# A six-layer decoder kernel: the order of its opening, ScalarE's share of the feature statistics, and where a key table is turned

## The chip, the cores and the metric

The kernel runs on one core of a Trainium2 chip. The metric is device time in microseconds, from one launch; a profiled execution gives the trace.

## What is computed

The input x has 128 sequences of 64 positions with 128 features, 8192 rows in all. Six blocks are added to it one after the other, each on a layer-normed x: a quantised grouped attention, a cross attention with an entangled query, a product-key memory, a causal attention with linear slopes, a cross attention with bounded logits, and a mixture of eight experts. The change touches what stands before the first block and what stands before the memory. The lines of the reference that these need:

```python
def weight_quant(w):                      # first attention
    scale = 1.0 / jnp.clip(jnp.mean(jnp.abs(w)), 1e-05, None)
    return jnp.clip(jnp.round(w * scale), -1, 1) / scale
...
entangled = jnp.tanh(jnp.einsum('bsd,ed->bse', jnp.concatenate([q, k], axis=-1), We) + be)   # first cross attention
...
x = inputs.reshape(b * n, d)              # memory, on the layer-normed x
mu = jnp.mean(x, axis=0)
var = jnp.mean(jnp.square(x - mu), axis=0)
xn = (x - mu) * jax.lax.rsqrt(var + BN_EPS) * gamma + beta
q = (xn @ w_q.T).reshape(b, n, 2, h, kd).transpose(2, 0, 1, 3, 4)
sim = jnp.einsum('pbnhd,hkpd->pbnhk', q, keys)
```

So the memory needs the mean and the variance of each feature over all 8192 rows before its first row can be scored.

## The kernel before

The rows are held in SBUF as 64 tiles of 128 rows (`xs`). Every engine has its own program, written out by hand, and they meet in semaphores. `staggered` runs a list of steps over the tiles (or over the 16 groups of four tiles), each step with a lag of its own, some iterations unrolled and the rest in a loop. Between stages VectorE counts up `phase`, and the other engines wait for their value of it.

**Opening.** SyncE loads x in four parts and then 37 blocks of weights and constants, all on the semaphore `loaded`. VectorE takes the row statistics of x while they come. Then it sums the absolute weights of the four quantised matrices (L1293) and signals `quantised`; TensorE multiplies these columns by ones to add up over partitions (L867, `sums_done`), and VectorE quantises the matrices with the result (L1298 to L1312). TensorE also folds weights (L869 to L876): the entangling matrix with the query and key matrices, their biases, and the 16 blocks of `w_q` with the keys into `Mk`, a matrix of 128x512. One small product, L873, uses the first columns of `Mk` as a scratch that VectorE filled. ScalarE copies the folds out of PSUM (L589 to L592, `folds_ready`). VectorE scales some weights, casts two mask matrices to bfloat16 (L1317, L1318), waits for the folds, copies blocks that hold ones into both buffers of the values (`blank_values`, L1332), spreads bias columns (L1337) and works out the row moments (`row_moments`, from L1349) and the factors of the quantised rows. Then the first attention starts.

**Feature statistics.** Before the memory, for each group of four tiles: VectorE normalises the four tiles into one of two buffers (`normed_groups`, L1405), TensorE transposes them into one of two PSUM banks (`transposed`, L884), ScalarE copies the bank into `xT_all` (`keep_xT`, L736), and VectorE takes the statistics of the 512 columns two groups later (`feature_stats`, L1599). Behind the last group VectorE puts the statistics together (L1602), ScalarE takes a square root (L596, `deviations(7, 1)`), VectorE makes the scale and the bias of each feature and starts the phase `memory`.

**Memory.** ScalarE first turns the key table `kin` into `KI` (L743, one activation with a strided read, `keys_turned`), then scales and shifts one tile after the other (`normed`, L747) for TensorE's scores (L1121). TensorE waits for the tables and for `keys_turned` before its first score. Each tile then goes through VectorE, ScalarE and GpSimd.

Of the kernel before, what the change touches and what calls it, by code (L numbers as in the profile page):

```python
# [7 lines left out]
P = 128  # L8
# [11 lines left out]
NKEY = 32  # L20
BLOCK = 32
PH = 8
# [3 lines left out]
GROUP = 4  # L26
# [81 lines left out]
def build(nc, x, ctxT, ctx, mask, consts, rows, cols, wq0, wk0, wv0, wo0, xWq, xWk, xWvT, xWeT, wqk, keysT, key_inT,  # L108
# [3 lines left out]
    with ExitStack() as es:  # L112
# [248 lines left out]
        keys_in = [sem("ctx_keys0_in"), sem("ctx_keys1_in")]  # L361
        ones_ready, sums_done, quantised, folds_done, folds_ready, bound_ready = (
# [54 lines left out]
        PROJ = dict(out0=0, attn1=NG, cross1=NG + NT)  # L417
        XSCALE = float(P) ** -0.5
# [71 lines left out]
        def _(pool):  # L490
            pool.memset(ones[:, :], 1.0).then_inc(ones_ready, 1)

# [92 lines left out]
        def _(act):  # L585
            act.wait_ge(loaded, 16 * N_LOADS)
            act.activation(sc[:, 2:3], sc[:, 1:2], ACT.Exp).then_inc(bound_ready, 1)
            act.wait_ge(folds_done, 1)
# [144 lines left out]

            def keep_xT(T):
                act.wait_ge(aT_raw, T.now(NORM["bn"]))
                act.activation(xT_g[:, T.t], psAg[T.u], ACT.Copy).then_inc(aT_ready, 1)  # L736
            staggered(nc, act, NG, [(1, keep_xT)])
# [4 lines left out]
            act.wait_ge(tables, 16 * (1 + P // NKEY))  # L742
            act.activation(KI.rearrange("p (j i) -> p i j", j=NKEY), kin.rearrange("p (i j) -> p i j", j=NKEY), ACT.Copy).then_inc(keys_turned, 1)  # L743
# [118 lines left out]
        def _(pe):  # L862

            pe.wait_ge(loaded, 16 * N_LOADS)
            pe.wait_ge(ones_ready, 1)
            pe.wait_ge(quantised, 1)
            pe.matmul(bank(3, 0, 4), ones[:, :], sc[:, 4:8], start=True, stop=True).then_inc(sums_done, 1)  # L867

# [4 lines left out]
            pe.matmul(bank(5, 0, 1), Mk[:, 0:P], sc[:, 31:32], start=True, stop=True)  # L873

            for n in range(2 * PH):
                ins = pe.matmul(bank(1, n * NKEY, NKEY), rqk[:, n, :], rkey[:, n, :], start=True, stop=True)  # L876
            ins.then_inc(folds_done, 1)

            def transposed(base, banks):
# [230 lines left out]
            staggered(nc, pe, NG, [(1, transposed(NORM["bn"], psAg))])  # L1110
# [148 lines left out]
        def _(dve):  # L1259
# [57 lines left out]
            dve.tensor_copy(maskq_b[:, :], C("mask_q"))  # L1317
            dve.tensor_copy(maskk_b[:, :, :].rearrange("p g c -> p (g c)"), C("mask_k"))  # L1318
# [23 lines left out]
            blank_values("vones_pairs")  # L1342
# [58 lines left out]
            def normed_groups(base):  # L1401
# [536 lines left out]
```

## Time and profile before

| | |
|---|---|
| time, median of 3 runs | 2658.8 us |
| lowest and highest | 2653.73 and 2671.69 us |
| profiled execution | 2659.77 us, of which the span 2658.0 us |
| mean granted clock of TensorE | 0.938 of full speed |
| TensorE busy | 2379.5 us (90% of the span) |
| VectorE busy | 2112.2 us (79%) |
| ScalarE busy | 1949.4 us (73%) |
| GpSimd busy | 775.0 us (29%) |

Times in the trace count from the start of the span. PE is TensorE's matmul, PEld its weight load, DVE is VectorE, ACT is ScalarE, POOL is GpSimd. L12 is line 12 of the kernel. Of the span, 0 to 59 is the opening, 576 to 610 are the feature statistics, 610 to 1320 is the memory.

### The profile page before, as it was taken

To read this page: it belongs to the slowest core of one execution; us is meant where nothing else is said; L and a number is where in the kernel's file an instruction comes from. 1 tells how busy PE (TensorE), PEld (TensorE's weight loads), DVE (VectorE), ACT (ScalarE), POOL (GpSimd) and SP (SyncE) were. 2 spreads that over 40 slices of the span, in tenths; PEclk is the share of its full clock that TensorE was granted. 3 is DMA by queue.
4 is the path that set the end of the run, shared out by engine and by line. 5 is a ranking of instruction groups with operands and counts; after the bars stand their busy time and mean duration, and the time that the engine had idled before them with its cause. 6 is when DMAs were issued, how large, how long until landed. Compare 5 with 4: busy or idle time off the path is not lost.

```text
span 2658.0 us, 95278 instructions
## 1 busy us (share of the span) xinstructions
PE 2379.5 (90%) x35020; PEld 1880.5 (71%) x35020; DVE 2112.2 (79%) x5477; ACT 1949.4 (73%) x3624; POOL 775.0 (29%) x917
## 2 busy tenths in 40 slices
PE   2999963876899999999989999899889999999999
PEld 1666642554788888888857766566868888888887
DVE  6777789687799999999767777688677777777776
ACT  1788863546799999999657777688667777777776
POOL 0455520004466666666433333111030000000000
PEclk9999985876799999999989999899689999999999
DMA  5000000000000000000020000111011111111111
GB/s 181 1 0 0 0 16 0 1 0 2 2 0 0 0 0 0 0 0 0 2 65 0 0 0 0 35 43 43 7 48 53 52 56 52 56 52 56 52 56 44
DMA packets 56803, 64.77 MB, mean 24 GB/s; under 512 B 7696, under 2 KB 35088, under 8 KB 56592
## 3 DMA queue, kind: packets, MB, share of 16 engines
q1 hardware_dynamic: 56720, 63.65, 7.8%
q8 instruction: 53, 0.87, 0.1%
q14 instruction: 30, 0.25, 0.0%
HBM read 59.17 MB, written 4.46 MB: 24 GB/s over the span
## 4 chain that ended last, share of the span: by engine, by line
PE 70%; DVE 16%; issue 10%; DVEq 1%; ACT 1%; POOL 0%; DMA 0%; ACTq 0%; POOLq 0%; SPq 0%
PE ps L957 5%; PE ps L1000 5%; PE ps L985 5%; PE ps L1228 4%; PE ps L1230 4%; PE ps L1206 4%; PE ps L1229 4%; PE ps L1208 4%; PE ps L1207 4%; PE ps L1013 3%; PE ps L972 3%; DVE work L1677 2%; PE ps L1126 2%; DVE work L1678 2%; DVE work L1684 2%
## 5 line engine op out<-in xcount | busy, mean ns | idle before, releaser
L501 POOL TENSOR_TENSOR work<-work,consts_sb 128x1024 f32<-128x1024 f32 x128 | 246.2, 1924 | 442.8 <-ACT work L625 404.1
L1138 PE MATMUL ps<-work 32*32 32x32 f32 x16384 | 250.1, 224 | 46.7 <-DVE work L1632 30.4
L1138 PEld LDWEIGHTS ps<-work 32*32 32x32 f32 x16384 | 242.8, 145 | 61.1 <-issue 61.1
L1812 DVE TENSOR_TENSOR h_low<-consts_sb,h_up 128x1024 fp32r<-128x1024 f32 x128 | 158.4, 1238 | 110.8 <-ACT h_up L849 110.7
L1433 DVE TENSOR_REDUCE work<-ps 128x8 f32<-128x512 f32 x256 | 169.9, 686 | 88.2 <-PE ps L957 82.3
L1206 PE MATMUL ps<-a_low,w_up 128*128 128x512 f32 x512 | 203.0, 397 | 0.9 <-DVE a_low L1787 0.9
L1228 PE MATMUL ps<-h_low,d_up 128*128 128x512 f32 x512 | 199.6, 390 | 2.0 <-DVE h_low L1812 2.0
L1208 PE MATMUL ps<-a_up,w_low 128*128 128x512 f32 x512 | 200.4, 391 | 0.0
L1207 PE MATMUL ps<-a_up,w_up 128*128 128x512 f32 x512 | 200.2, 391 | 0.0
L1812 DVE TENSOR_TENSOR h_low<-small_w,h_up 128x1024 fp32r<-128x1024 f32 x128 | 158.9, 1241 | 51.7 <-ACT h_up L849 51.7
L1230 PE MATMUL ps<-h_up,d_low 128*128 128x512 f32 x512 | 199.3, 389 | 0.0
L1229 PE MATMUL ps<-h_up,d_up 128*128 128x512 f32 x512 | 199.2, 389 | 0.0
L768 ACT ACTIVATE work<-work 128x128 f32<-128x128 f32 x512 | 163.3, 494 | 13.3 <-issue 13.3
L849 ACT ACTIVATE h_up<-small_w 128x1024 fp32r<-128x1024 f32 x128 | 135.8, 1061 | 49.6 <-PE ps L1230 49.6
L849 ACT ACTIVATE h_up<-consts_sb 128x1024 fp32r<-128x1024 f32 x128 | 135.8, 1061 | 48.8 <-PE ps L1230 48.8
L1443 DVE TENSOR_TENSOR work<-ps,work 128x512 f32<-128x512 f32 x256 | 169.2, 682 | 0.2 <-issue 0.2
L842 ACT ACTIVATE consts_sb<-ps 128x1024 f32<-128x1024 f32 x128 | 131.8, 1030 | 45.0 <-PE ps L1208 44.3
L985 PE MATMUL ps<-consts_sb,work 128*128 128x128 f32 x1024 | 161.8, 282 | 0.3 <-ACT work L608 0.2
L778 ACT ACTIVATE ps<-work 128x128 f32<-128x128 f32 x512 | 153.6, 356 | 10.0 <-POOL work L547 6.9
L644 ACT ACTIVATE work<-ps 64x128 f32<-64x128 f32 x256 | 72.6, 284 | 115.1 <-PE ps L938 78.7
L842 ACT ACTIVATE small_w<-ps 128x1024 f32<-128x1024 f32 x128 | 131.8, 1030 | 30.4 <-PE ps L1208 30.4
L1126 PEld LDWEIGHTS ps<-big,work 128*128 128x128 f32 x1024 | 127.6, 196 | 30.9 <-issue 30.9
(270 smaller groups left out, 6359.7 us busy)
## 6 DMA issues: line engine op xcount, KB each, us to landing
gates_spread<-gate_rows SPq DMA_DIRECT2D x128, 256.0 KB, 3.1
ctxT_all<-in_ctxT SPq DMA_DIRECT2D x1, 4096.0 KB, 12.8
work<-in_ctx SPq DMA_DIRECT2D x64, 64.0 KB, 1.8
work<-in_ctxT SPq DMA_DIRECT2D x64, 64.0 KB, 1.8
out<-x_all SPq DMA_DIRECT2D x16, 256.0 KB, 3.5
big<-in_up SPq DMA_DIRECT2D x1, 2048.0 KB, 8.5
consts_sb<-in_consts SPq DMA_DIRECT2D x1, 936.0 KB
w<-in_key_inT SPq DMA_DIRECT2D x1, 512.0 KB, 3.7
```

The lines of the kernel that those rows point to most:

```text
L501: pool.tensor_tensor(KX[:, u].rearrange("p b (h k) -> p b h k", h=PER_SET), KC[:, u].unsqueeze(2).to_broadcast([P, 2, PER_SET, SEQ]), own_ ...
L842: act.activation(hid[n], psU[n], ACT.Gelu_apprx_tanh).then_inc(hid_ready, 1)
L849: act.activation(h_up[:, n], hid[n], ACT.Copy).then_inc(h_up_ready, 1)
L985: ins = pe.transpose(psPT[:, half, n * P:n * P + P], PQ[:, T.u, i * P:i * P + P], ident)
L1138: ins = pe.matmul(psW[rows, n // 16, :, n % 16], XT[rows, T.u, :, n], YT[rows, T.u, :, n], start=True, stop=True)
L1206: pe.matmul(to, upper, a_low[:, u, :], start=True, stop=False)
L1207: pe.matmul(to, upper, a_up[:, u, :], start=False, stop=False)
L1208: ins = pe.matmul(to, lower, a_up[:, u, :], start=False, stop=True)
L1228: pe.matmul(psD[e % 2], d_up[:, e, at, :], h_low[:, k % RING, c, :], start=first and c == 0, stop=False)
L1229: pe.matmul(psD[e % 2], d_up[:, e, at, :], h_up[:, k % RING, c, :], start=False, stop=False)
L1230: ins = pe.matmul(psD[e % 2], d_low[:, e, at, :], h_up[:, k % RING, c, :], start=False, stop=last and c == 1)
L1812: dve.tensor_tensor(h_low[:, n], hid[n], h_up[:, n].bitcast(F32), ALU.subtract).then_inc(h_split, 1)
```

## The change

In the opening, TensorE does the folds first, as soon as the loads are in, and the sums over partitions and the small product L873 after them; the mask casts go from VectorE to ScalarE; the copies of the blocks of ones go from VectorE to GpSimd. Two semaphores tell VectorE that they are done. In the feature statistics, VectorE normalises two of the four tiles of a group and ScalarE the other two, as an activation with the row's deviation as scale and the negative scaled mean as bias; VectorE works out that bias once for all rows ahead of the phase; TensorE waits for both halves. ScalarE turns the key table behind its last copy and ahead of the square root of this stage, no longer behind the phase `memory`.

```diff
@@ gpsimd
+            pool.wait_ge(loaded, 16 * N_LOADS)
+            for u in range(2):
+                ins = pool.tensor_copy(VB[:, u, :], C("vones_pairs"))
+            ins.then_inc(blanks_ready, 1)
@@ scalar, opening
             act.activation(sc[:, 2:3], sc[:, 1:2], ACT.Exp).then_inc(bound_ready, 1)
+            act.activation(maskq_b[:, :], C("mask_q"), ACT.Copy)
+            act.activation(maskk_b[:, :, :].rearrange("p g c -> p (g c)"), C("mask_k"), ACT.Copy).then_inc(masks_ready, 1)
             act.wait_ge(folds_done, 1)
@@ scalar, feature statistics (ROWS_BESIDE = 2)
+            act.wait_ge(phase, PHASE["bn"])
+
+            def normed_beside(T):
+                need(act, aT_raw, T.before(2, NORM["bn"]))
+                for t in range(GROUP - ROWS_BESIDE, GROUP):
+                    ins = act.activation(xng[:, T.u, t, :], xs_g[:, T.t, t, :], ACT.Identity, scale=rs_g[:, T.t, t:t + 1],
+                                         bias=group_cols(less_mean_q[:, :])[:, T.t, t:t + 1])
+                ins.then_inc(xn_beside, 1)
+
             def keep_xT(T):
                 act.wait_ge(aT_raw, T.now(NORM["bn"]))
                 act.activation(xT_g[:, T.t], psAg[T.u], ACT.Copy).then_inc(aT_ready, 1)
-            staggered(nc, act, NG, [(1, keep_xT)])
-            deviations(7, 1)
-
-
-            act.wait_ge(phase, PHASE["memory"])
+            staggered(nc, act, NG, [(0, normed_beside), (1, keep_xT)])
             act.wait_ge(tables, 16 * (1 + P // NKEY))
             act.activation(KI.rearrange("p (j i) -> p i j", j=NKEY), kin.rearrange("p (i j) -> p i j", j=NKEY), ACT.Copy).then_inc(keys_turned, 1)
+            deviations(7, 1)
+
+
+            act.wait_ge(phase, PHASE["memory"])
@@ tensor, opening
             pe.wait_ge(loaded, 16 * N_LOADS)
-            pe.wait_ge(ones_ready, 1)
-            pe.wait_ge(quantised, 1)
-            pe.matmul(bank(3, 0, 4), ones[:, :], sc[:, 4:8], start=True, stop=True).then_inc(sums_done, 1)
-
             pe.matmul(bank(0, 0), raw[:, RWQ, :], raw[:, RWE1, :], start=True, stop=True)
             pe.matmul(bank(0, P), raw[:, RWK, :], raw[:, RWE2, :], start=True, stop=True)
             pe.matmul(bank(4, 0, 1), raw[:, RWE1, :], K("xbq"), start=True, stop=False)
             pe.matmul(bank(4, 0, 1), raw[:, RWE2, :], K("xbk"), start=False, stop=True)
-            pe.matmul(bank(5, 0, 1), Mk[:, 0:P], sc[:, 31:32], start=True, stop=True)
-
             for n in range(2 * PH):
-                ins = pe.matmul(bank(1, n * NKEY, NKEY), rqk[:, n, :], rkey[:, n, :], start=True, stop=True)
-            ins.then_inc(folds_done, 1)
+                pe.matmul(bank(1, n * NKEY, NKEY), rqk[:, n, :], rkey[:, n, :], start=True, stop=True)
+            pe.wait_ge(ones_ready, 1)
+            pe.wait_ge(quantised, 1)
+            pe.matmul(bank(3, 0, 4), ones[:, :], sc[:, 4:8], start=True, stop=True).then_inc(sums_done, 1)
+            pe.matmul(bank(5, 0, 1), Mk[:, 0:P], sc[:, 31:32], start=True, stop=True).then_inc(folds_done, 1)
@@ tensor, transposed(base, banks, beside=None), called with xn_beside in the feature statistics
                     pe.wait_ge(xn_ready, T.now(base))
+                    if beside is not None:
+                        pe.wait_ge(beside, T.now())
@@ vector, opening
-            dve.tensor_copy(maskq_b[:, :], C("mask_q"))
-            dve.tensor_copy(maskk_b[:, :, :].rearrange("p g c -> p (g c)"), C("mask_k"))
...
-            blank_values("vones_pairs")
+            dve.wait_ge(masks_ready, 1)
+            dve.wait_ge(blanks_ready, 1)
@@ vector, feature statistics
             rsqrt(rs[:, :], var)
+            dve.scalar_tensor_tensor(out=less_mean_q[:, :], in0=mv[:, 0, :], scalar=-1.0, in1=rs[:, :], op0=ALU.mult, op1=ALU.mult)
+            dve.drain()
             dve.sem_inc(phase, 1)
...
-            staggered(nc, dve, NG, [(0, normed_groups(NORM["bn"])), (2, feature_stats)])
+            staggered(nc, dve, NG, [(0, normed_groups(NORM["bn"], GROUP - ROWS_BESIDE)), (2, feature_stats)])
```

## Rows read from the trace of the kernel before

**Rows 1.** The timeline of the opening: start, duration, engine, line, operation, idle before.
```profile
35.37 0.20 ACT L587 ACTIVATE scalars<-scalars 128x1 f32<-128x1 f32 x1 [33.37 <-DMA small_w<-in_wout]
...
39.89 0.56 PE L867 MATMUL ps<-scalars,ones 128*128 128x4 f32 x2 [39.89 <-DVEq L1294]
...
40.49 0.35 DVE L1298 TENSOR_SCALAR scalars<-ps 128x1 f32<-128x1 f32 x4 [0.77 <-PE ps L867]
...
42.44 7.01 PE L876 MATMUL ps<-work 128*128 128x32 f32 x32
...
44.89 0.22 DVE L1317 CAST mask_q_bf<-consts_sb 128x128 bf16<-128x128 f32 x1
...
49.49 0.16 DVE L1320 TENSOR_TENSOR scalars<-ps,cols_sb 128x1 f32<-128x1 f32 x1 [3.79 <-PE ps L876]
...
50.62 0.06 DVE L1341 MEMSET scalars<- 128x1 f32 x1 [0.47 <-ACT Mk L592]
...
51.07 0.14 DVE L1337 COPY bq<-cols_sb 64x1 f32<-64x1 f32 x1
...
51.57 0.27 DVE L1349 TENSOR_TENSOR mv<-st_all 128x64 f32<-128x64 f32 x1
```

**Rows 2.** The timeline of the first attention, two operations over 1024 columns.
```profile
61.92 1.90 POOL L501 TENSOR_TENSOR work<-work,consts_sb 128x1024 f32<-128x1024 f32 x1 [60.99 <-ACT work L625]
...
71.31 1.06 ACT L608 ACTIVATE work<-work 128x1024 f32<-128x1024 f32 x1
```

**Rows 3.** The timeline of the feature statistics, one group.
```profile
589.69 1.10 DVE L1405 TENSOR_SCALAR work<-x_all,mv,rstd 128x128 f32 x4
590.71 0.68 DVE L1599 BATCH_NORM_STATS2 bn_stats_all<-big  x1
...
590.93 1.11 PE L884 MATMUL ps<-consts_sb,work 128*128 128x128 f32 x4 [0.51 <-DVE work L1405]
...
592.17 0.60 ACT L736 ACTIVATE big<-ps 128x512 f32 x1 [1.03 <-PE ps L884]
```

**Rows 4.** The same timeline, the first group and what follows the last.
```profile
579.24 2.14 DVE L1405 TENSOR_SCALAR work<-x_all,mv,rstd 128x128 f32<-128x128 f32 x8
...
602.64 1.10 DVE L1405 TENSOR_SCALAR work<-x_all,mv,rstd 128x128 f32 x4
...
604.95 0.60 ACT L736 ACTIVATE big<-ps 128x512 f32<-128x512 f32 x1 [0.85 <-PE ps L884]
...
607.29 0.20 ACT L596 ACTIVATE t<-t 128x1 f32<-128x1 f32 x1 [1.74 <-DVE t L1265]
...
608.45 1.94 ACT L743 ACTIVATE work<-w 128x1024 f32<-128x1024 f32 x1 [0.96 <-DVEq L1611]
610.19 0.84 ACT L747 ACTIVATE work<-big,scalars 128x128 f32<-128x128 f32 x2
```

**Rows 5.** Timelines of the first attention and of the routing, prices of single operations.
```profile
58.12 0.22 DVE L1389 SCALAR_TENSOR_TENSOR less_mean_q<-mv,quant_scale 128x64 f32<-128x64 f32 x1
58.41 0.88 ACT L656 ACTIVATE work<-x_all,less_mean_q,quant_scale 128x128 f32<-128x128 f32 x2 [2.79 <-DVEq L1390]
...
1888.21 0.60 ACT L831 ACTIVATE ctxT_all<-ps 128x512 f32<-128x512 f32 x1 [3.41 <-PE ps L884]
1888.71 0.59 ACT L832 ACTIVATE work<-ps 128x512 f32<-128x512 f32 x1
```

**Rows 6.** ScalarE's timeline in the memory stage, the normalised tile of three iterations.
```profile
649.38 0.46 ACT L747 ACTIVATE work<-big,scalars 128x128 f32<-128x128 f32 x1
...
741.64 0.47 ACT L747 ACTIVATE work<-big,scalars 128x128 f32 x1
...
783.81 0.48 ACT L747 ACTIVATE work<-big,scalars 128x128 f32 x1
```

**Rows 7.** Stretches: length, PE, PEld, DVE, ACT, POOL busy (instructions), granted clock, DMA.
```profile
580.00:607.00 27.00, 17.68 (x64) 11.47 (x64) 26.01 (x79) 9.56 (x16) 0.00 (x0) 0.50 0.00 0
...
700.00:720.00 20.00, 15.36 (x328) 13.65 (x326) 13.47 (x65) 13.07 (x32) 7.25 (x10) 0.83 0.01 2
```

More of the change, by code:

```diff
@@ L361, in build @@
         keys_in = [sem("ctx_keys0_in"), sem("ctx_keys1_in")]
+        masks_ready, blanks_ready = sem("masks_ready"), sem("blanks_ready")
+        xn_beside = sem("xn_beside_ready")
         ones_ready, sums_done, quantised, folds_done, folds_ready, bound_ready = (
@@ L417, in build @@
         PROJ = dict(out0=0, attn1=NG, cross1=NG + NT)
+        ROWS_BESIDE = 2
         XSCALE = float(P) ** -0.5
@@ L736, in keep_xT @@
                 act.activation(xT_g[:, T.t], psAg[T.u], ACT.Copy).then_inc(aT_ready, 1)
-            staggered(nc, act, NG, [(1, keep_xT)])
+            staggered(nc, act, NG, [(0, normed_beside), (1, keep_xT)])
+            act.wait_ge(tables, 16 * (1 + P // NKEY))
+            act.activation(KI.rearrange("p (j i) -> p i j", j=NKEY), kin.rearrange("p (i j) -> p i j", j=NKEY), ACT.Copy).then_inc(keys_turned, 1)
             deviations(7, 1)
             act.wait_ge(phase, PHASE["memory"])
-            act.wait_ge(tables, 16 * (1 + P // NKEY))
-            act.activation(KI.rearrange("p (j i) -> p i j", j=NKEY), kin.rearrange("p (i j) -> p i j", j=NKEY), ACT.Copy).then_inc(keys_turned, 1)
             def normed(T):
@@ L872, in _, with transposed @@
             pe.matmul(bank(4, 0, 1), raw[:, RWE2, :], K("xbk"), start=False, stop=True)
-            pe.matmul(bank(5, 0, 1), Mk[:, 0:P], sc[:, 31:32], start=True, stop=True)
             for n in range(2 * PH):
-                ins = pe.matmul(bank(1, n * NKEY, NKEY), rqk[:, n, :], rkey[:, n, :], start=True, stop=True)
-            ins.then_inc(folds_done, 1)
-            def transposed(base, banks):
+                pe.matmul(bank(1, n * NKEY, NKEY), rqk[:, n, :], rkey[:, n, :], start=True, stop=True)
[3 more added lines that the diff above has]
+            pe.matmul(bank(5, 0, 1), Mk[:, 0:P], sc[:, 31:32], start=True, stop=True).then_inc(folds_done, 1)
+            def transposed(base, banks, beside=None):
                 def seg(T):
                     pe.wait_ge(xn_ready, T.now(base))
+                    if beside is not None:
+                        pe.wait_ge(beside, T.now())
                     need(pe, aT_ready, T.before(len(banks), base))
@@ L1109, in _ @@
             pe.wait_ge(phase, PHASE["bn"])
-            staggered(nc, pe, NG, [(1, transposed(NORM["bn"], psAg))])
+            staggered(nc, pe, NG, [(1, transposed(NORM["bn"], psAg, xn_beside))])
             pe.wait_ge(phase, PHASE["memory"])
@@ L1399, in quantised_rows, with normed_groups @@
                 dve.tensor_tensor(xn[:, u, :], xn[:, u, :], tile_col(s_in[:, 1, :], T).to_broadcast([P, P]), ALU.mult).then_inc(xn_ready, 1)
-            def normed_groups(base):
+            def normed_groups(base, tiles=GROUP):
                 def seg(T):
                     need(dve, aT_raw, T.before(2, base))
-                    for t in range(GROUP):
+                    for t in range(tiles):
                         ins = dve.tensor_scalar(xng[:, T.u, t, :], xs_g[:, T.t, t, :], mean_g[:, T.t, t:t + 1], rs_g[:, T.t, t:t + 1],
```

## The prediction

> **What bounds the kernel now.** I read the share of each engine first, then the chain of waits of the two stretches that the diff touches, and then their timelines. TensorE carries most of the kernel (the table above), but both edits lie in places where it does not. In the opening the reader is to see two chains crossing at TensorE. All loads are in at 35.37, when ScalarE starts its first instruction behind them, yet TensorE stands until 39.89, because its first instruction (the sums, L867) waits for VectorE's sums of absolute weights; the folds follow and end at 42.44 + 7.01 = 49.45 [rows 1]. VectorE, which got its sums at 40.49, is through with quantising at 44.89, does the two mask casts, and then waits for the folds until 49.49 [rows 1]. So the end of the folds, not VectorE, sets the opening: behind them ScalarE copies them out, VectorE goes on at 50.62, copies two blocks of ones, spreads bias columns from 51.07 and starts the row moments at 51.57 [rows 1]. The moments themselves and all that follows them are unchanged, so what counts is when L1349 starts.
>
> In the feature statistics VectorE sets the pace: four normalised tiles from 589.69, the statistics of an earlier group at 590.71, and (602.64 - 589.69) / 8 = 1.62 us a group [rows 3, 4]. TensorE's four transposes take 1.11 of it and ScalarE's copy 0.60 [rows 3]. Behind the last group the chain is serial: last copy at 604.95, square root at 607.29, then the turned key table (L743) for 1.94 on ScalarE, with the first normalised tile of the memory stage queued behind it at 610.19 [rows 4].
>
> **Opening, part by part.** The folds now start at the end of the loads. The way from the end of the sums (39.89 + 0.56 = 40.45) to the end of the folds is 9.0 [rows 1], in which the small product L873 is one of the two-pass instructions; the rest takes about 8.6, and with a first instruction from a cold start some 8.9. From 35.45 they end at 44.3. The sums, ready long before on VectorE's side, now wait behind them: they take the 0.56 that they take now, and VectorE starts L1298 at 44.9 where it started at 40.49 [rows 1]. That is the price of the new order: 4.4 us of quantising (40.49 to 44.89, [rows 1]), which ran under the folds, now stand behind them, so VectorE reaches L1320 at 49.3. By then the folds are copied out: L873 ends 0.45 after the sums, at 45.3, ScalarE's four copies fit between 49.49 and 50.62 now [rows 1], so they are done by 46.4. From L1320 to VectorE's wait for them are 0.66 (49.49 to 50.62 less the 0.47 that L1341 stood), and of the 0.95 from 50.62 to 51.57 the copies of ones go, 0.39 from the end of the memset to 51.07: 0.56 remain [rows 1]. Moments start at 49.3 + 0.66 + 0.05 + 0.56 = 50.6 in place of 51.57: **1.0 us gained**. The mask casts save nothing beyond this, since they ran in VectorE's wait; were they still there, the new order would pay their 0.8 us.
>
> What hides the moved work: the casts on ScalarE are 128x128 and 128x1024 elements; an activation of 128x1024 takes 1.06 [rows 2], both together at most 2.1, done by 38 where ScalarE waits until 45.3. The two copies of ones on GpSimd, 128x288 each, cannot cost more than its 128x1024 product, 1.90 [rows 2]: at most 3.8, done by 39.3, needed at 50. If GpSimd or ScalarE slowed VectorE there, its sums of absolute weights have 4.4 us of room before TensorE asks for them. The unknown is the start of the folds: TensorE has never started behind the loads in this trace. If it starts at once and at the present pace I get 1.0; every microsecond that it starts later goes straight against it. As bounds I take 0.3 (folds 0.7 late) and 1.4 (no cost for the cold start, and the sums' 0.56 partly under the last fold).
>
> **Feature statistics.** VectorE drops two of four normalisations: four come at 1.02 from start to start of the next operation, 0.255 each [rows 3], so its group takes 1.62 - 0.51 = 1.11. ScalarE gains two activations of 128x128 with a scale and a bias column for each. The row to price them is L656, the same form: two in 0.88, and one alone is 0.49, so 0.39 from start to start [rows 5]. Its copy of 128x512 out of PSUM holds the engine for 0.50 before the next starts (1888.21 to 1888.71, [rows 5]). ScalarE's work is thus 2 x 0.39 + 0.50 = 1.28 a group, more than VectorE's 1.11 and TensorE's 1.11. ScalarE becomes the bound, and a loop goes through TensorE: the copy of a group cannot start before its transposes, which cannot start before ScalarE's second half is written. From the start of that half: 0.39 + 0.49 until it is written, 0.14 until TensorE starts (589.69 + 1.10 to 590.93) and 1.24 until the copy starts (590.93 to 592.17) [rows 3], together 2.26; ScalarE itself would come to that copy after 2 x 1.28 - 0.50 = 2.06. So it stands 0.2 there, and two groups take 2.26 + 0.50 = 2.76: **1.38 a group**, with ends of 1.11 (VectorE's floor) and 1.62 (nothing gained).
>
> From the timeline of before: VectorE starts its first group at 579.24 [rows 4]. The new product for the negative scaled mean and its drain put 0.3 in front (its like in the opening, L1389, starts at 58.12, and ScalarE behind it at 58.41 [rows 5]), so ScalarE starts at 579.6. The first copy needs 0.88 + 0.1 + 1.2 and starts at 581.75; the third group starts at 582.25, the last, 13 groups on, at 600.2, and its copy 2.26 later at 602.45, where it is 604.95 now [rows 4]: **2.5 us gained**, between a loss of 0.3 (1.62 a group and the extra product) and a gain of 5.5 (1.11). VectorE's own half and its statistics (0.60) wait for ScalarE, and nobody waits for them but the last group.
>
> **The key table** goes ahead of the square root on ScalarE. It starts 0.50 behind the last copy's start and holds the engine for 1.94, less 0.2 that the next activation overlaps (608.45 + 1.94 against 610.19, [rows 4]): free 2.24 to 2.44 after the copy's start. The square root is due 607.29 - 604.95 = 2.34 after it [rows 4]. So the table fits under the last statistics, with at most 0.1 of delay, and the first normalised tile starts where L743 starts now: 1.74 less 0.05, **1.7 us gained** (bounds 1.5 and 1.74). Its loads were issued a stage earlier, so the wait that moves with it is met; behind it on ScalarE only the square root is queued.
>
> **The sum**: 1.0 + 2.5 + 1.7 = 5.2 us. The profiled execution took 2659.77 (span 2658.0), so 2654.6; it lies 1 us above the median of the three runs, 2658.8, from which the same sum gives 2653.6. I say **2654**.
>
> **Rivals.** *ScalarE is a worse place than its rows say.* If the activations did not overlap in this mix, two groups would take 2 x 0.49 + 0.14 + 1.24 + 0.60 = 2.96, or 1.48 a group, and with register work in the loop up to 1.6; the gain of the stage falls to 1.2 or to nothing, and the time to 2656 to 2657. For it: the forms of L656 run singly in most of the trace; against it: its pair does overlap [rows 5]. A rule stands on this side. The Trainium skill, "ScalarE: Activation LUTs", section "Rules for kernel authors", says to give adds and multiplies to VectorE and not to ScalarE. The rows agree on the single price, 0.39 against 0.255 [rows 3, 5], but the stage is bound by the sum on one engine; if the rule held for the stage, the time would be this rival's.
>
> *The clock settles sooner.* Through the whole statistics stage the granted clock is 0.50, the lower level, 1.2 GHz, and it is mixed (0.83) as late as 700 to 720 in the memory stage [rows 7]. The tiles of the memory stage then cost more than they need: from 649.38 to 741.64 seven tiles take 92.3, where four later ones take (783.81 - 741.64) / 4 = 10.54 each [rows 6]. That is 92.3 - 73.8 = 18.4 us lost while the level goes up and down. The three runs of one kernel lie 18 us apart, just as much. If half of this is saved, the time is 2654 - 9 = 2645; all of it gives 2636.
>
> *Slower: the clock settles later.* The same place with the other sign. A tile of that stretch costs 92.3 / 7 = 13.2, or 2.6 more than a settled one [rows 6]. The change is undone when the mixed stretch lasts two tiles longer (5.2 / 2.6); with four or five more the time is 2660 to 2666. For it: the edits move the start of the stage by 5 us and leave TensorE's light work in front of it as it is; against it: nothing in them adds idle time inside the memory stage. The Trainium skill, "TensorE: Matmul & The Clock Gate", Part 1, says that when the clock rises varies between runs of one kernel. No row here shows two runs; by that sentence either sign is luck and not an effect of the edits.
>
> *The change does not do what it says in the opening.* If TensorE starts the folds over a microsecond later than the loads, or the sums wait longer than 0.6 behind them, the quantising chain eats the gain: 1.0 becomes nothing, the time 2655 to 2656. For it: quantising does move from under the folds to behind them.
>
> **How the numbers follow.** Forecast as summed: 0.54, with its own range 2650 to 2658 from the bounds above. ScalarE worse: 0.13. Clock sooner: 0.14. Clock later: 0.14. Opening without gain: 0.05. Leaving out the outer half of both clock cases gives the range, 2642 to 2666. One per cent is 26.6 us, about what a measurement of this kernel can tell from no change: faster needs 2632, more than the sum and the whole 18.4 together (23.6), so 0.03; slower needs 2685, 12 more tiles of mixed clock, so 0.03; within it 0.94.
>
> **What would show it.** L876 starting near 37.4 and L867 after 44; L1298 some 4.4 later and L1349 near 50.6. L736 and L1599 at 1.38 a group, ScalarE without idle time but a short wait for TensorE, VectorE with gaps before its statistics. L743 before the square root and the first L747 about 0.1 behind the last product of the scaling. Wrong would be: a group at 1.5 or above, L1349 not before 51.5, or seven tiles behind the third of the memory stage far from 92 us.

## The result, and the profile after

The changed kernel took 2651.36 us (median of 20 runs, 2645.54 to 2655.1), the kernel before 2661.06 (20 runs, 2653.73 to 2671.69): a ratio of 0.9963, 95% interval 0.9954 to 0.9972, which is 9.7 us (7.4 to 12.2). Measured once more, beside the last three kernels below, the same two gave 0.9976 (0.9963 to 0.9988), 6.4 us (3.2 to 9.8). The ratio and its interval are worked out from all runs of both kernels, so a ratio need not be the quotient of the medians (in this second measurement they lie 8.0 us apart). The forecast of 2654 was for 5.2 us. The profiled execution took 2654.87 (span 2653.1), at the same mean granted clock as before, 0.938.

The timeline of the opening of the changed kernel answers to [rows 1]:

```profile
35.76 0.80 PE L884 MATMUL ps<-work 128*128 128x128 f32 x2 [35.76 <-DMA small_w<-in_wout]
35.77 0.79 POOL L498 COPY work<-consts_sb 128x288 f32<-128x288 f32 x2 [34.84 <-DMA small_w<-in_wout]
...
36.05 1.04 ACT L597 ACTIVATE mask_k_bf<-consts_sb 128x1024 bf16<-128x1024 f32 x1
...
37.49 7.01 PE L889 MATMUL ps<-work 128*128 128x32 f32 x32
...
44.32 0.57 PE L892 MATMUL ps<-scalars,ones 128*128 128x4 f32 x2
...
44.92 0.35 DVE L1316 TENSOR_SCALAR scalars<-ps 128x1 f32<-128x1 f32 x4 [4.94 <-PE ps L892]
45.35 0.28 ACT L599 ACTIVATE small_w<-ps 128x128 f32<-128x128 f32 x1 [8.26 <-PE ps L893]
...
49.32 0.15 DVE L1336 TENSOR_TENSOR scalars<-ps,cols_sb 128x1 f32<-128x1 f32 x1
...
50.15 0.15 DVE L1353 COPY bq<-cols_sb 64x1 f32<-64x1 f32 x1
...
50.66 0.27 DVE L1366 TENSOR_TENSOR mv<-st_all 128x64 f32<-128x64 f32 x1
```

TensorE now starts with the end of the loads, the key folds at 37.49 in place of 42.44. VectorE stands 4.94 for the sums, then has the 4.4 of quantising in front of it; everything else is done long before it is asked for. The row moments start at 50.66 in place of 51.57: 0.91 earlier, although the loads ended 0.37 later in this execution.

The feature statistics, two groups from the middle, then what follows the last one; they answer to [rows 3, 4]:

```profile
585.42 0.87 ACT L749 ACTIVATE work<-x_all,less_mean_q,rstd 128x128 f32 x2
585.87 0.69 DVE L1618 BATCH_NORM_STATS2 bn_stats_all<-big  x1 [0.22 <-issue]
586.19 0.58 ACT L755 ACTIVATE big<-ps 128x512 f32 x1
...
586.56 2.21 PE L902 MATMUL ps<-consts_sb,work 128*128 128x128 f32 x8 [0.64 <-ACT work L749]
586.67 0.87 ACT L749 ACTIVATE work<-x_all,less_mean_q,rstd 128x128 f32 x2
...
587.83 0.60 ACT L755 ACTIVATE big<-ps 128x512 f32 x1 [0.29 <-PE ps L902]
...
599.01 0.60 ACT L755 ACTIVATE big<-ps 128x512 f32<-128x512 f32 x1 [0.74 <-PE ps L902]
599.50 1.93 ACT L758 ACTIVATE work<-w 128x1024 f32<-128x1024 f32 x1
...
601.35 0.20 ACT L606 ACTIVATE t<-t 128x1 f32<-128x1 f32 x1
...
602.51 0.88 ACT L766 ACTIVATE work<-big,scalars 128x128 f32<-128x128 f32 x2 [0.96 <-DVEq L1630]
```

The pattern has two groups in it: one copy waits for TensorE (0.29), the next does not. Eight groups, from the ScalarE half that starts at 583.81 to the one at 595.30, take 11.49, or 1.44 each, against 1.62. The key table runs from 599.50, and the square root starts 2.34 behind the last copy, exactly as before (604.95 to 607.29): nothing was pushed aside. The first normalised tile starts at 602.51 in place of 610.19.

Between the two, the row that was missed. Five marks per kernel, before and after: first row moments 51.57 and 50.66; second 377.58 and 373.91; those of the statistics stage 576.61 and 572.82; first normalised tile 610.19 and 602.51; moments behind the memory stage 1335.66 and 1326.75. The differences are 0.91, 3.67, 3.79, 7.68 and 8.91. So the first attention, which the diff does not touch, gave 2.76 (326.01 became 323.25). All 64 instances of its scaling by a column on VectorE, before and after (shortest, median and longest, in ns):

```profile
L1399 DVE TENSOR_TENSOR work<-work,quant_scale x64: 291/293/1957, 59.3 to 359.2; 128x128 f32<-128x128 f32 x64
```

```profile
L1416 DVE TENSOR_TENSOR work<-work,quant_scale x64: 291/293/294, 58.4 to 355.5; 128x128 f32<-128x128 f32 x64
```

One of the 64 took 1957 ns. The timeline of the kernel before at that place:

```profile
85.70 0.69 DVE L1443 TENSOR_TENSOR work<-ps,work 128x512 f32<-128x512 f32 x1 [0.22 <-issue]
...
86.47 1.90 POOL L501 TENSOR_TENSOR work<-work,consts_sb 128x1024 f32<-128x1024 f32 x1 [2.34 <-ACT work L625]
86.56 1.96 DVE L1399 TENSOR_TENSOR work<-work,quant_scale 128x128 f32<-128x128 f32 x1
...
88.57 0.33 PE L896 MATMUL ps<-consts_sb,work 128*128 128x128 f32 x1 [0.83 <-DVE work L1399]
```

VectorE stood 0.22 for nothing that the profile shows, and its scaling came 0.09 behind GpSimd's product of 128x1024 instead of ahead of it, and ended 0.15 behind it. In the changed kernel the same scaling starts at 85.45, 0.48 ahead of the product at 85.93. Two things make up the 0.57 between: the scaling follows the one before it by 5.11 (81.45 to 86.56) where it takes 4.73 in the changed kernel (80.72 to 85.45), and the product comes 0.19 sooner behind its own predecessor (81.81 to 86.47 against 81.08 to 85.93). The Trainium skill, "SBUF — State Buffer", section "SBUF: two separate sides", says that a VectorE operation with two inputs from SBUF and a GpSimd operation that reads SBUF share one pair of ports, and that whichever starts first holds it for its whole instruction. The trace agrees: 1.96 beside 1.90, against 0.29 alone. TensorE then stood 0.83, and in the stretches that follow its granted clock fell (the last figure but two):

```profile
88.00:90.00 2.00, 1.37 (x15) 0.97 (x15) 1.85 (x5) 0.49 (x3) 0.83 (x2) 1.00 0.00 0
90.00:92.00 2.00, 2.00 (x40) 1.85 (x39) 1.58 (x4) 1.30 (x5) 0.00 (x0) 0.88 0.00 0
92.00:94.00 2.00, 2.00 (x10) 1.16 (x13) 1.08 (x5) 1.56 (x4) 1.03 (x1) 0.50 0.00 0
```

Its 64x512 matmuls went from a median of 600 ns (those from 81.6 to 87.1) to 1063 ns for the one tile at 93.2. In the changed kernel there is no such stand, no long scaling, and the clock reads 1.00 from 60 to 104.

The sixth and the tenth of the 64 scalings, before and after, enclose the place:

```profile
81.45 0.29 DVE L1399 TENSOR_TENSOR work<-work,quant_scale 128x128 f32<-128x128 f32 x1
...
103.59 0.29 DVE L1399 TENSOR_TENSOR work<-work,quant_scale 128x128 f32<-128x128 f32 x1
```

```profile
80.72 0.29 DVE L1416 TENSOR_TENSOR work<-work,quant_scale 128x128 f32<-128x128 f32 x1
...
99.90 0.29 DVE L1416 TENSOR_TENSOR work<-work,quant_scale 128x128 f32<-128x128 f32 x1
```

Between the two lie 22.14 before and 19.18 after. Outside them the two executions keep step: the sixth starts 29.88 and 30.06 behind the first row moments, and from the tenth to the second row moments it is 273.99 and 274.01. So the difference is made there: 2.96, less the 0.18 by which the sixth tile came sooner before.

### The profile page after: what moved, and what is told of

Its sections match the earlier page's. It is cut to its first block, busy times and chain, and to the rows that moved or that the text cites. A ratio compares the mean times of both kernels' runs of the same rounds, so it can differ in the third digit from the quotient of the medians.

```text
span 2653.1 us, 95300 instructions
## 1 busy us (share of the span) xinstructions
PE 2381.4 (90%) x35020; PEld 1882.0 (71%) x35020; DVE 2103.0 (79%) x5442; ACT 1962.1 (74%) x3658; POOL 775.9 (29%) x919
## 4 chain that ended last, share of the span: by engine, by line
PE 71%; DVE 15%; issue 9%; ACT 2%; SPq 1%; DVEq 1%; POOL 0%; ACTq 0%; DMA 0%; POOLq 0%
PE ps L975 5%; PE ps L1018 5%; PE ps L1003 5%; PE ps L1246 4%; PE ps L1248 4%; PE ps L1224 4%; PE ps L1247 4%; PE ps L1226 4%; PE ps L1225 4%; PE ps L990 3%; PE ps L1031 3%; DVE work L1696 2%; PE ps L1144 2%; DVE work L1697 2%; DVE work L1703 2%
```

## The experiments

Theories A, B and C are told in the first of the texts on record. The later ones use two more names. *Theory D*: the 2.8 us are the price of that one collision, stand, long scaling, fall of the clock. *Theory S*: what removed the collision is that VectorE has a shorter program in the opening, not the order on TensorE. The rival to both is luck of one execution. Kernels 1 to 4, 5 to 8 and 9 to 12 each ran on one chip with shared runs of the kernel before.

| kernel | median | before | ratio (95%) | first moments | first attention |
|---|---|---|---|---|---|
| before (shown) | 2661.06 | | | 51.57 | 326.01, collision |
| changed | 2651.36 | 2661.06 | 0.9963 (0.9954-0.9972) | 50.66 | 323.25 |
| 1 opening alone | 2655.12 | 2659.07 | 0.9992 (0.998-1.0004) | 50.38 | 322.10 |
| 2 halves alone | 2655.41 | 2659.07 | 0.999 (0.9981-0.9999) | 51.73 | 325.51, collision |
| 3 key table alone | 2657.12 | 2659.07 | 0.9988 (0.9978-0.9998) | 51.71 | 325.92, collision |
| 4 sums between folds | 2650.15 | 2659.07 | 0.9969 (0.9958-0.998) | 47.50 | 322.17 |
| 5 GpSimd waits | 2655.28 | 2657.79 | 0.9986 (0.9977-0.9994) | 51.76 | 323.31 |
| 6 old order | 2651.47 | 2657.79 | 0.9968 (0.9954-0.9982) | 51.33 | 322.28 |
| 7 order alone | 2658.56 | 2657.79 | 1.0 (0.9989-1.0011) | 51.90 | 329.48, collision |
| 8 later copy | 2651.61 | 2657.79 | 0.9976 (0.9965-0.9987) | 50.70 | 323.11 |
| 9 changed, again | 2649.43 | 2657.44 | 0.9976 (0.9963-0.9988) | 50.37 | 322.30 |
| 10 padded | 2651.8 | 2657.44 | 0.9977 (0.9968-0.9986) | 50.42 | 322.00 |
| 11 sums between, again | 2648.1 | 2657.44 | 0.9967 (0.9954-0.998) | 47.53 | 326.47 |
| 12 sums between, one row | 2643.89 | 2657.44 | 0.995 (0.9937-0.9963) | 47.50 | 322.16 |

"First attention" is the time from the first row moments to the second ones in the profiled execution; "collision" marks the 0.22 stand with a scaling of 1.95 to 1.96 behind it. The first attention also depends on the tile at which TensorE's matmuls reach their higher pace: its sixth scaling starts 28.8 to 30.1 behind the first moments, and 31.6 in number 11. From the sixth scaling to the tenth it is 19.2 in every execution without the collision (19.49 in number 5, 20.85 in number 11) and 22.1 in those with it (26.5 in number 7).

**1. The opening's edits alone.**

```diff
+            act.activation(maskq_b[:, :], C("mask_q"), ACT.Copy)
+            act.activation(maskk_b[:, :, :].rearrange("p g c -> p (g c)"), C("mask_k"), ACT.Copy).then_inc(masks_ready, 1)
...
-            pe.matmul(bank(3, 0, 4), ones[:, :], sc[:, 4:8], start=True, stop=True).then_inc(sums_done, 1)
...
+            pe.matmul(bank(3, 0, 4), ones[:, :], sc[:, 4:8], start=True, stop=True).then_inc(sums_done, 1)
...
-            dve.tensor_copy(maskq_b[:, :], C("mask_q"))
-            blank_values("vones_pairs")
```

> Only the opening's edits; feature statistics and key table as before. The direct gain read from the two traces is 0.9 to 1.3 us (the row moments start 0.9 earlier though the loads ended 0.4 later). Theory A (the time is the sum of the direct gains, the rest of the 9.7 us is spread between runs): about 1 us faster than before. Theory B (the new order of the opening also changes how TensorE's clock rises in the first attention, where one dip of the clock is gone and 2.8 us with it): 3 to 5 us faster, and in the trace the exponentials of the first attention come at 4.73 us from the fifth tile on, with no gap of 5.9 or 6.5 us. Theory C (the extra gain is made in the memory stage): about 1 us.

The moments came at 50.38, 1.19 earlier, and the first attention took 322.10 without a collision, 3.9 less. Of these 2.95 lie between the sixth and the tenth scaling (19.19 against 22.14); the other 1.0 is that the sixth came sooner (28.90 behind the moments against 29.88), ahead of the place of the collision. The dip of the clock is gone, as theory B said. Profile and times part here: the rows give 5.1 us by the second moments, the timed runs 2.1 (-1.1 to 5.3), which does not decide between A and B.

**2. The halves on ScalarE alone.**

```diff
-            staggered(nc, act, NG, [(1, keep_xT)])
+            staggered(nc, act, NG, [(0, normed_beside), (1, keep_xT)])
```

> Only the shared normalising of the feature statistics; opening and key table as before. Direct gain expected from the trace of the changed kernel: 1.44 us a group in place of 1.62, less the extra product, so 2.2 us from the row moments to the last copy. Theory A: 2 us faster than before. Theory B: 2 us, with the gap in the first attention still there. Theory C (an earlier and differently paced end of the statistics shortens the mixed clock of the first memory tiles): 4 to 7 us, with the seven tiles from the sixth at well under 91 us.

From the moments of the stage (576.22) to the first normalised tile (607.62) it took 31.40 against 33.58: 2.2 us. The collision is there, at 86.28. The timed runs are 2.7 us faster (0.3 to 5.1).

**3. The key table alone.**

```diff
+            act.wait_ge(tables, 16 * (1 + P // NKEY))
+            act.activation(KI.rearrange("p (j i) -> p i j", j=NKEY), kin.rearrange("p (i j) -> p i j", j=NKEY), ACT.Copy).then_inc(keys_turned, 1)
             deviations(7, 1)
             act.wait_ge(phase, PHASE["memory"])
```

> Only the key table turned ahead of the square root. Direct gain: 1.7 us between the square root and the first normalised tile. Theory A: 1.7 us faster than before. Theory B: the same. Theory C: 3 to 6 us, for TensorE then stands 1.7 us less before the memory stage.

The same stretch took 31.84 (576.61 to 608.45), 1.74 less, and the square root started at 607.28, where it was 607.29. The collision is there, at 86.61. The timed runs are 3.2 us faster (0.5 to 5.9). Theory C falls with numbers 1 to 3: from the first normalised tile of the memory stage to the moments behind it took 726.0, 726.7 and 725.4, against 725.5 before.

**4. The sums between the folds.** The changed kernel, with the sums and the small product behind the fifth of the 16 key folds, where VectorE has its own sums ready.

```diff
-            for n in range(2 * PH):
+            for n in range(5):
                 pe.matmul(bank(1, n * NKEY, NKEY), rqk[:, n, :], rkey[:, n, :], start=True, stop=True)
...
-            pe.matmul(bank(5, 0, 1), Mk[:, 0:P], sc[:, 31:32], start=True, stop=True).then_inc(folds_done, 1)
+            pe.matmul(bank(5, 0, 1), Mk[:, 0:P], sc[:, 31:32], start=True, stop=True)
+            for n in range(5, 2 * PH):
+                ins = pe.matmul(bank(1, n * NKEY, NKEY), rqk[:, n, :], rkey[:, n, :], start=True, stop=True)
+            ins.then_inc(folds_done, 1)
```

> The changed kernel, but the sums over partitions and the small product stand behind the fifth of the sixteen key folds and not behind all. TensorE reaches them at about 39.9, when VectorE's sums are ready, so quantising runs under the other eleven folds again. If the 4.4 us of quantising behind the folds are the price of the new order, as predicted, the row moments start near 47.2 in place of 50.7: 3.5 us earlier, and the time is 3.5 us below the changed kernel's (about 13 below before). Rival: the sums hold up the folds, or VectorE has another wait behind them, and less than 1 us is won.

Its opening:

```profile
40.02 0.56 PE L892 MATMUL ps<-scalars,ones 128*128 128x4 f32 x2 [0.29 <-DVEq L1315]
...
40.62 0.35 DVE L1319 TENSOR_SCALAR scalars<-ps 128x1 f32<-128x1 f32 x4 [0.77 <-PE ps L892]
...
45.78 0.16 DVE L1339 TENSOR_TENSOR scalars<-ps,cols_sb 128x1 f32<-128x1 f32 x1 [0.67 <-PE ps L895]
...
47.50 0.27 DVE L1369 TENSOR_TENSOR mv<-st_all 128x64 f32<-128x64 f32 x1
```

Quantising runs under the folds again (L1319 at 40.62) and the folds start early too; VectorE stands only 0.67 for them. The moments come at 47.50, 3.16 ahead of the changed kernel's: of the 4.4 that the prediction named as the price of the order, this gives back most. The time cannot be set against the changed kernel's here, since the two did not run side by side; number 11 does that.

**5. The kernel before, without the collision.** GpSimd's product in the first attention waits until VectorE has scaled the next tile.

```diff
+                    if base == ATTN["attn0"]:
+                        pool.wait_ge(xn_ready, T.ahead(1, NORM["attn0"], NT))
...
-            staggered(nc, pool, NT, [(0, spread(ATTN["attn0"])), (0, add_output_bias)])
+            staggered(nc, pool, NT, [(1, spread(ATTN["attn0"])), (1, add_output_bias)])
```

> The kernel before, with GpSimd's spread of the keys in the first attention waiting until VectorE has scaled the quantised rows of the next tile; nothing else is changed. In the kernel before, and in the two experiments with its opening, one such scaling of 128x128 takes 1.96 us in place of 0.29, beside GpSimd's product of 1.90, TensorE stands 0.8 us for it, and 3 us later the granted clock falls to 0.50 for some 3 us. Theory D (that overlap makes the gap in the first attention): no scaling above 0.3 us, no fall of the clock at 91 us, the exponentials at 4.73 from the fifth on, and 2.5 to 4 us less than before. Rival (the clock falls by itself and the long scaling is beside the point): the fall stays, within 1 us of before.

```profile
85.84 0.69 DVE L1445 TENSOR_TENSOR work<-ps,work 128x512 f32<-128x512 f32 x1 [0.22 <-issue]
...
86.70 0.29 DVE L1401 TENSOR_TENSOR work<-work,quant_scale 128x128 f32<-128x128 f32 x1
...
87.07 1.91 POOL L503 TENSOR_TENSOR work<-work,consts_sb 128x1024 f32<-128x1024 f32 x1 [2.79 <-DVE work L1401]
```

The stand of 0.22 is still there, but GpSimd now starts behind the scaling, which takes 0.29; the clock reads 1.00 throughout, and the first attention takes 323.31, 2.70 less. The sixth scaling comes where it came before (29.83 behind the moments, 29.88 before), and from it to the tenth it is 19.49, against 22.14 with the collision and 19.18 in the changed kernel. Theory D holds: the collision costs 2.65, and the stand alone 0.3. The timed runs are 3.7 us faster (1.6 to 6.1) than the kernel before. The profiled execution is the longest of this kernel's runs (2662.75): it lost the gain again in the stage behind 1660, which took 218.7 here and 212.6 before.

**6. The changed kernel with TensorE's old order.**

```diff
+            pe.wait_ge(ones_ready, 1)
+            pe.wait_ge(quantised, 1)
+            pe.matmul(bank(3, 0, 4), ones[:, :], sc[:, 4:8], start=True, stop=True).then_inc(sums_done, 1)
             pe.matmul(bank(0, 0), raw[:, RWQ, :], raw[:, RWE1, :], start=True, stop=True)
```

> The changed kernel with TensorE's order of before in the opening: sums and small product ahead of the folds; casts and copies of ones stay off VectorE. Row moments 0.4 earlier than in the kernel before (the copies of ones), so 0.5 later than in the changed kernel. Theory S (the overlap in the first attention is gone because VectorE's program is four instructions shorter, and a stall of 0.45 us ahead of it falls elsewhere): no long scaling, 0.5 us above the changed kernel. Theory O (it is gone because of the order on TensorE): a scaling of 1.96 us is back, some 3 us above the changed kernel.

**7. The kernel before with the new order alone.**

```diff
-            pe.matmul(bank(3, 0, 4), ones[:, :], sc[:, 4:8], start=True, stop=True).then_inc(sums_done, 1)
             pe.matmul(bank(0, 0), raw[:, RWQ, :], raw[:, RWE1, :], start=True, stop=True)
...
+            pe.matmul(bank(3, 0, 4), ones[:, :], sc[:, 4:8], start=True, stop=True).then_inc(sums_done, 1)
+            pe.matmul(bank(5, 0, 1), Mk[:, 0:P], sc[:, 31:32], start=True, stop=True).then_inc(folds_done, 1)
```

> The kernel before with the folds ahead of the sums on TensorE and nothing else. Casts and copies stay on VectorE, behind quantising: by the prediction's sum the row moments start 0.2 later than before (4.4 of quantising now behind the folds, less the wait for the folds). Theory S: the long scaling stays, within 1 us of before. Theory O: it is gone, 2 to 3 us less than before.

The two answer each other. With the casts and copies moved and the order old (6) the collision is gone; with the order new and the casts and copies on VectorE (7) it is there, and cost more than before (329.48: the granted clock was at 0.50 from 90 to 103). So not the order but the moves remove it: casts and copies off VectorE, two waits in their place. The order by itself gains nothing in the time (ratio 1.0), and in the opening each part alone is worth little: against the end of the loads the moments start at 16.20 before, 16.01 with the order alone, 15.87 with the moves alone and 14.92 with both. The order pays only where the casts are off VectorE, as the prediction said.

**8. ScalarE's copy two groups behind.** Meant to take the loop through TensorE out of the feature statistics.

```diff
-            staggered(nc, act, NG, [(0, normed_beside), (1, keep_xT)])
+            staggered(nc, act, NG, [(0, normed_beside), (2, keep_xT)])
...
-            staggered(nc, dve, NG, [(0, normed_groups(NORM["bn"], GROUP - ROWS_BESIDE)), (2, feature_stats)])
+            staggered(nc, dve, NG, [(0, normed_groups(NORM["bn"], GROUP - ROWS_BESIDE)), (3, feature_stats)])
```

> The changed kernel with ScalarE's copy two groups behind its normalising in place of one, and the statistics three behind in place of two. If the loop of two groups through TensorE sets 1.43 us a group, as predicted, ScalarE no longer waits for the transposes and the group falls to its own 1.28: 13 groups x 0.15 = 2 us below the changed kernel, less one more group at the end. Rival: ScalarE's work itself is 1.43 with its waits and register work, and nothing is won.

The 1.43 that the text calls predicted is near the measured 1.44; the prediction had 1.38. A group took 1.39 where 1.28 was expected, and the stretch 29.31 against 29.69: 0.4 us of the 2 expected. The timeline shows the wait that took the loop's place:

```profile
584.80 0.88 ACT L749 ACTIVATE work<-x_all,less_mean_q,rstd 128x128 f32 x2
584.95 0.71 PEld L902 LDWEIGHTS ps<-consts_sb,work 128*128 128x128 f32 x4 [0.81 <-ACT big L755]
...
585.59 0.57 ACT L755 ACTIVATE big<-ps 128x512 f32 x1
```

TensorE writes into two banks, and a copy that comes a group later frees its bank a group later: TensorE waits for ScalarE (0.81) where ScalarE waited for TensorE. ScalarE's groups alternate between 1.27 and 1.52; in the longer ones it stands 0.16 to 0.17, with nothing in the profile to wait for. That TensorE's wait is behind this is likely, and not shown.

**9. The changed kernel again**, unaltered, as the yardstick for the last three.

> The changed kernel once more, unaltered, as the yardstick for the other three kernels of this call. Theory S (the shorter VectorE program takes the overlap with GpSimd out of the first attention): the scaling of the first attention stays at 0.29 in every tile, moments near 50.7 and 373.9, and a median about 8 us below the kernel before. Rival (the last 2.8 us were luck of one execution): a 1.96 scaling in the first attention in this execution too, the second moments near 377, and a gain nearer to 5 us.

No collision (longest scaling 294 ns), first attention 322.30. From the moments of the statistics stage to the first normalised tile 29.68, against 29.69 in the first execution.

**10. Four fillings on VectorE** in the places of the casts and copies.

```diff
+            dve.memset(sc[:, 8:9], 0.0)
+            dve.memset(sc[:, 9:10], 0.0)
             dve.wait_ge(folds_done, 1)
...
             dve.wait_ge(blanks_ready, 1)
+            dve.memset(sc[:, 10:11], 0.0)
+            dve.memset(sc[:, 11:12], 0.0)
```

> The changed kernel with four fillings of one column on VectorE, about 0.06 us each, two in the place of the two casts and two in the place of the two copies of ones; nothing reads them. Theory S in its strict form (it is the number of instructions on VectorE ahead of the first attention that decides where VectorE stands): the stand of 0.2 ahead of the second pass over the scores at about 85, the scaling of 1.96 beside GpSimd and the fall of the clock come back, the first moments 0.1 to 0.2 later, the second ones 2.8 to 3.0 later than in the control, near 376.8, and the time 3 us above the control. Rival (what decides is the time or the kind of the work taken off, or the order on TensorE): no stand, no long scaling, second moments within 0.2 of the control.

No stand, no long scaling, first attention 322.00: theory S in its strict form, by the number of instructions, falls. That doesn't clear the instructions altogether. The view of transfers counts fetches of instructions: before, two packets of that kind fall between 86.4 and 86.6, in the control one each at 84.2 to 84.4 and 84.5 to 84.7, and with the fillings at 82.0 to 82.2 and 83.9 to 84.1. With the four instructions one fetch came over 2 us sooner, and not where it lay before; the change also adds two waits to VectorE, which the fillings leave in. In the kernel before the two fetches lie behind the stand (85.48 to 85.70), so nothing here shows that a fetch caused it.

**11. The sums between the folds, beside the control.**

> The changed kernel with the sums and the small product of TensorE behind the fifth of the 16 key folds, again, now beside the changed kernel on the same chip. If the opening is worth what its row says, the moments lie at 47.5 against 50.7 and the median 3.2 us below the control; if the memory stage's changing clock swallows it, the moments are as early and the median is within 1 us of the control.

The moments came at 47.53 again, 2.84 ahead of the control, and the median is 1.3 us lower; the two intervals overlap, so the times do not show a gain. Its profiled execution shows why one execution says little: the same program, in number 4 and here, with the 64x512 matmuls of the first tiles (shortest, median, longest in ns, in the stretch from 71 to 83).

```profile
L978 PE MATMUL ps<-work x24: 589/614/647, 71.9 to 81.9; 64*64 64x512 f32 x24
```

```profile
L978 PE MATMUL ps<-work x16: 747/1084/1113, 71.9 to 81.3; 64*64 64x512 f32 x16
```

In the first TensorE was at its higher pace from the tile at 71.9 on, in the second from about 82 (the granted clock's column reads 1.00 in both). That cost 4.3 us of the first attention (322.17 and 326.47), with no collision in either.

**12. The same, with one row in four on ScalarE.**

```diff
-        ROWS_BESIDE = 2
+        ROWS_BESIDE = 1
```

> The kernel with the sums between the folds, and one of four rows instead of two normalised by ScalarE. By the sums of rows VectorE has 3 x 0.255 + 0.60 = 1.37 a group and ScalarE 0.39 + 0.50 = 0.89, so VectorE is the bound at 1.37 and the loop through TensorE has room: 16 groups gain 1.0 over 1.435, and the time is 4 us below the control. Rival (VectorE's first half comes 0.5 later and the loop through TensorE still bounds): 1.43 a group or more, nothing gained on the kernel with the sums between.

```profile
583.80 0.85 DVE L1425 TENSOR_SCALAR work<-x_all,mv,rstd 128x128 f32 x3
...
584.56 0.69 DVE L1621 BATCH_NORM_STATS2 bn_stats_all<-big  x1
584.74 0.60 ACT L755 ACTIVATE big<-ps 128x512 f32 x1 [0.45 <-PE ps L905]
...
585.16 0.85 DVE L1425 TENSOR_SCALAR work<-x_all,mv,rstd 128x128 f32 x3
```

VectorE goes from 583.80 to 585.16 without a gap, 1.36 a group, and is the bound; ScalarE waits. The stretch took 28.31, against 29.68 in the control: 1.4 us. The median is 5.5 us under the control's and the ratio 0.995, the best of all kernels here; its longest run (2645.25) is shorter than the shortest of number 11 (2647.51). The rows account for 2.87 of it in the opening and 1.37 here; the rest is of the size of the differences between executions.

## Why the prediction was right, and where it was not

The time, the range and the sign held; the sum was too small by a term it did not have. That 2654 came within 3 us of the time is in part luck: the base was 2.3 us too low (2658.8, the median of three runs, against 2661.06 of twenty), and the gain was 4.5 too small.

**The opening, 1.0.** Measured 0.91, and 1.20 in the second execution. The folds started at 37.49 (37.4 was forecast), the sums ended the queue, VectorE's first step behind them came 4.43 later than before (4.4) and the moments at 50.66 (50.6). The price of the order is real: kernel 4 took 3.16 of it back. The 0.3 that the sum put on the first instruction's cold start was in no row of the kernel before; from TensorE's first instruction to the end of the folds it took 8.74 (35.76 to 44.50), where the sum had 8.6 without it and 8.9 with it.

**The statistics, 2.5.** Measured 2.15: the last copy came 28.34 behind the stage's moments before, 26.19 after; kernel 2 alone gave 2.2. A group takes 1.44, not 1.38. The shape was right, one wait for TensorE in two groups, and where nothing waits ScalarE's group takes 1.25 (585.42 to 586.67), against 1.28 in the sum. The term that was too small is the loop: from the start of a half to its own copy it takes 2.41 (585.42 to 587.83) and not 2.26, because TensorE starts 0.27 behind the end of the half (585.42 + 0.87 to 586.56), where 0.14 had been read from VectorE's hand-over. The measured 1.44 lies between the forecast's 1.38 and the rival's 1.48, but the rival's mechanism did not occur: its activations would not overlap, and the pair took 0.87, as its row had said. The stage gained 2.15 with half of the normalising on ScalarE. So the rule for adds and multiplies that the prediction took from the Trainium skill, "ScalarE: Activation LUTs", section "Rules for kernel authors", did not hold for the stage as a whole, though the price of a single row agrees with it.

**The key table, 1.7.** Measured 1.74, at no delay of the square root.

**The step that failed** is in the first part: "The moments themselves and all that follows them are unchanged, so what counts is when L1349 starts." The instructions were unchanged; their times were not. The first attention took 2.8 us less, because a collision of VectorE with GpSimd is missing that was in the kernel before, in plain sight as a longest instance of 1957 ns in a group whose median is 293. With it the rows give 0.91 + 2.76 + 2.15 + 1.74 = 7.6 us, which lies in the intervals of both measurements (7.4 to 12.2 and 3.2 to 9.8); 5.2 lies only in the second. What is shown: that the collision costs this (kernel 5: 2.65, and 0.3 for the stand), and that it goes with the casts and copies on VectorE and not with the order on TensorE. All five profiled programs that keep them there have the 0.22 stand at 85 to 86, and none of the nine executions without them has it. What stays open is why VectorE stands there: the number of instructions alone does not bring it back (kernel 10), and a program with exactly the old positions of the fetches but without the casts was not tried.

**The rivals of the clock.** Seven tiles of the memory stage took 91.2, not far from 92.3: neither rival occurred in that place. But TensorE did spend different times at its lower pace in different executions, in other stages, at 3.7 and 4.3 us a time, where the rivals had priced 9 us and, the other way, 5 and more. In the stage behind 1660 the control kept the lower level longer than the padded kernel, in stretches that answer to each other (granted clock, last figure but two; control first):

```profile
1680.00:1690.00 10.00, 10.00 (x103) 6.75 (x102) 4.43 (x13) 4.90 (x6) 1.19 (x4) 0.50 0.10 28
1690.00:1700.00 10.00, 10.00 (x155) 6.75 (x147) 6.95 (x17) 6.72 (x9) 1.21 (x5) 0.85 0.15 42
```

```profile
1680.00:1690.00 10.00, 10.00 (x157) 6.85 (x153) 6.74 (x19) 7.38 (x9) 1.78 (x6) 0.89 0.15 42
1690.00:1700.00 10.00, 9.95 (x173) 7.04 (x169) 8.44 (x19) 8.09 (x10) 1.78 (x6) 1.00 0.15 42
```

At 0.50 the upper pair moves 103 matmuls in 10 us, the lower 157 at 0.89. The stage took 216.3 in the control and in the first profile of the changed kernel, 212.9 in the padded kernel and 212.6 before. That is most of why the changed kernel's profiled span is only 4.9 shorter although it was 8.9 ahead at 1326.75: it gave 3.7 back there, at the lower clock. It is no term of the change: over the fourteen profiled executions the stage takes from 210.0 (number 2) to 218.7 (number 5), and 212.9 in number 8, which has all of the change in it. The Trainium skill, "TensorE: Matmul & The Clock Gate", Part 1, says that when the clock rises differs between runs of one kernel. The pair of number 4 and number 11 agrees in the pace of the matmuls, with 4.3 us for one such rise, though the granted clock's column reads 1.00 in both.

## What to carry to other kernels

Before summing a change's terms, look in every repeated group for a longest instance far above its median: it can be a collision that a shift of an engine's program takes away or brings, here worth more in the rows than any one of the three intended edits. Here a new order on one engine paid only with the work that it uncovers on another moved away, and a better place for two instructions (behind the fifth of sixteen folds) gave most of that price back. Split a stage between engines by what each then has to do in a whole group, copies and statistics included: one row in four on ScalarE beat two in four (28.31 against 29.68 for the stretch).

## What the runs showed of the hardware that was not expected

VectorE stood 0.22 us once, with nothing in the profile to wait for, in the same instruction of five different programs, and with four small instructions more a fetch of instructions came over 2 us sooner. A 128x128 product on VectorE that starts 0.09 us behind a 128x1024 product on GpSimd takes 1.96 instead of 0.29. A single stand of 0.83 us on TensorE was followed by a fall of the granted clock to 0.50 for one tile in one kernel (3.0 us from the sixth scaling to the tenth, stands included) and for more than two in another (7.3).
